# First attention: K's stack read by three DMAs of 32 partitions, Q projected a half batch sooner, scatters issued batch by batch

**Profiler page.** The page is one execution under the profiler, slowest core; times in us unless marked ns, Lnnn a source line. Parts: engine busy times, 40 slices in busy tenths (PEclk is TensorE's granted clock), DMA queues, the critical chain, the costliest instruction groups (busy, mean ns, idle before and its releaser), DMA issues.

```text
span 1199.2 us, 23123 instructions
## 1 busy us (share of the span) xinstructions
PE 970.8 (81%) x8011; PEld 890.7 (74%) x8011; DVE 703.5 (59%) x1996; ACT 529.2 (44%) x1171; POOL 469.5 (39%) x475
## 2 busy tenths in 40 slices
PE   3579897898888852999999937673599999999994
PEld 3567786786677742999999925453499999999994
DVE  5345574566556562666665536776567767777251
ACT  2466685776766742454444313230233333342120
POOL 3112225124222133444444367355354555544322
PEclk8798898989889875999999979885699999999997
DMA  5997988769677306565666566532434454433101
GB/s 133 158 234 188 180 157 180 150 138 159 136 141 144 75 24 176 158 175 158 159 192 173 156 192 195 178 108 77 170 87 104 115 140 103 119 98 85 18 4 19
DMA packets 108340, 160.53 MB, mean 134 GB/s; under 512 B 11568, under 2 KB 96272, under 8 KB 106288
## 3 DMA queue, kind: packets, MB, share of 16 engines
q1 hardware_dynamic: 97856, 140.66, 48.6%
q0 software_dynamic: 10352, 18.15, 6.2%
HBM read 104.94 MB, written 54.87 MB: 133 GB/s over the span
## 4 chain that ended last, share of the span: by engine, by line
PE 56%; DVE 15%; issue 8%; DMA 7%; POOL 5%; ACT 4%; SPq 2%; another core or an unknown queue 1%; ACTq 0%; DVEq 0%; POOLq 0%
PE ps L278 39%; PE ps L392 6%; PE ps L404 4%; DMA y_scratch<-YY 3%; PE ps L384 3%; DVE HTH L1236 2%; ACT PP L715 2%; POOL gth L1520 2%; DMA k_scratch<-KHL 1%; POOL rs L1406 1%; DVE WL L874 1%; PE ps L618 1%; PE ps L355 1%; DVE XN L1076 1%
## 5 line engine op out<-in xcount | busy, mean ns | idle before, releaser
L278 PE MATMUL ps<-XGH,WH 128*128 128x280 f32 (+1 forms) x768 | 222.9, 290 | 16.1 <-DVE XGL L1222 14.2
L278 PE MATMUL ps<-XGL,WH 128*128 128x280 f32 (+1 forms) x768 | 223.2, 291 | 0.0
L278 PE MATMUL ps<-XGH,WL 128*128 128x280 f32 (+1 forms) x768 | 222.9, 290 | 0.0
L1475 POOL TENSOR_TENSOR HTL<-GT,HTH 128x280 fp32r<-128x280 f32 x128 | 127.6, 997 | 240.2 <-DVE HTH L1236 240.2
L1122 DVE CUSTOM_DVE_ANT_0 NS<-ps,negm 112x375 f32<-112x375 f32 x256 | 138.1, 545 | 138.6 <-PE ps L384 129.5
L715 ACT ACTIVATE PP<-NS,MN 112x375 f32<-112x375 f32 x256 | 156.3, 611 | 14.3 <-DVE MN L1122 13.9
L278 PEld LDWEIGHTS ps<-XGH,WH 128*128 128x128 f32 x768 | 148.1, 193 | 19.2 <-DVE XGL L1222 15.9
L278 PE MATMUL ps<-WH,HTH 128*112 128x256 f32 x568 | 161.8, 285 | 0.3 <-POOL HTL L1475 0.3
L278 PE MATMUL ps<-WL,HTH 128*112 128x256 f32 x568 | 159.4, 281 | 0.0
L278 PE MATMUL ps<-WH,HTL 128*112 128x256 f32 x568 | 159.4, 281 | 0.0
L392 PE MATMUL ps<-cst,PP 112*125 112x112 f32 x768 | 143.6, 299 | 18.2 <-ACT PP L715 12.8
(11 more groups left out here) (213 smaller groups left out, 1854.6 us busy)
## 6 DMA issues: line engine op xcount, KB each, us to landing
WG<-in_v SPq DMA_DIRECT2D x48, 512.0 KB
KST<-k_scratch SPq DMA_DIRECT2D x96, 188.0 KB, 6.0
WG<-in_w SPq DMA_DIRECT2D x32, 512.0 KB
k_scratch<-KHL SPq DMA_DIRECT2D x64, 188.0 KB
CT<-in_ctx_t SPq DMA_DIRECT2D x32, 375.0 KB, 8.5
xg_scratch<-zero SPq DMA_DIRECT2D x8, 1289.8 KB
CN<-in_ctx_n SPq DMA_DIRECT2D x16, 375.0 KB
QST<-q_scratch SPq DMA_DIRECT2D x48, 112.0 KB, 10.1
```

Source lines behind the costliest of these rows:

```text
L278: m = e.matmul(out_ap, l, r, start=n == 0, stop=n == len(steps) - 1)
L1475: e.tensor_tensor(HTL[:, f, cols], GT[:, gi % 3, :], HTH[:, f, cols], ALU.subtract).then_inc(hl_pool[layer], 1)
```

**Old kernel.**

| what | value |
|---|---|
| median of 3 runs (lowest, highest) | 1199.12 us (1195.75, 1202.1) |
| profiled execution: its time, its span | 1201.14 us, 1199.2 us |
| mean granted TensorE clock | 0.895 of full speed |
| busy: PE, DVE, ACT, POOL | 970.8, 703.5, 529.2, 469.5 us |
| DMA | 160.53 MB, mean 134 GB/s |
| attention 0, first to last score matmul | 43.96 to 426.29 us |

**Reference program.**

```
x = x + xattn(layernorm(x), ctx, wq, wk, wv, wo)      # 16 batches, 112 rows, 375 keys, 16 heads of 16
x = x + moe_gelu(layernorm(x), top 2 of 8 experts)     # capacity 560 rows per expert, F = 1024
x = x + attention(layernorm(x), ctx, ctx, mask)        # one head of width 256
x = x + moe_swiglu(layernorm(x), top 2 of 8 experts)   # sparse mixer routing
```

**Change tried.** K's stack has another row order: the terms lie over each other in blocks of 32 partitions (even head's 16 rows, then odd head's), so three DMAs of 32 partitions and 376 KB read it. Q's stack follows that order, still in six DMAs of 16 partitions. Q of pair 1, with the rows of batches 2 and 3, is projected before the loop; in the loop the rows and Q of the next pair are projected in odd batches (b = 1, 3, ..., 11), with `q_lo` at head 1 of the following even batch. There the pair's stack is needed two batches later. SP writes and reads Q at the head of its even iterations. The memsets of `QST` go from POOL to DVE, one ahead of everything, one before the loop; POOL's other memsets come ahead of its first reciprocal roots. Four loads of expert weights (`sp_chunk`, 512 KB each) go from SP's start to its iteration 6. `pool_scatter` takes a batch instead of a chunk, and a chunk's four batches are put at heads 6, 11, 13 and 15 of the batch that had all eight DMAs.

```diff
-KTERMS, QTERMS = (0, 0, 1), (0, 1, 0)
+KTERMS, QTERMS = (0, 1, 0), (0, 0, 1)
...
@@ pe_attention0
             for g in range(2):
                 project_k(1, g)
+            for b in (2, 3):
+                project_x(b)
+            project_q(1)
...
-                    if b % 2 == 0 and h in (9, 10):
-                        project_x(b + 2 + h - 9)
-                    if b % 2 == 0 and h == 15:
-                        project_q(b // 2 + 1)
+                if b % 2 and b + 3 < B:
+                    if h in (9, 10):
+                        project_x(b + 3 + h - 9)
+                    if h == 15:
+                        project_q(b // 2 + 2)
...
@@ pool_attention0
-                if b >= 3 and h == 6 and ends_chunk(b - 3) is not None:
-                    pool_scatter(e, 0, ends_chunk(b - 3))
+                if b >= 3 and h in (6, 11, 13, 15) and ends_chunk(b - 3) is not None:
+                    b0, nb = CHUNKS0[ends_chunk(b - 3)]
+                    i = (6, 11, 13, 15).index(h)
+                    if i < nb:
+                        pool_scatter(e, 0, b0 + i)
...
@@ stack_k
-                stack(KST[:, b % 2], k_d.ap()[b % 2], KTERMS, d_kst[b % 2])
+                for t in range(3):
+                    e.dma_start(KST[32 * t:32 * t + 32, b % 2].bitcast(F32).rearrange("p j n -> p (j n)"),
+                                k_d.ap()[b % 2, :, KTERMS[t]].rearrange("r j n -> r (j n)")).then_inc(d_kst[b % 2], 16)
...
@@ sp_attention0
             for b in range(B):
+                if b and b % 2 == 0 and b + 2 < B:
+                    write_q(b // 2 + 1)
+                    stack_q(b // 2 + 1)
                 if b + 4 < B:
                     context(b + 4)
                 if b + 2 < B:
                     write_k(b + 2)
-                    if b % 2 == 0:
-                        write_q(b // 2 + 1)
                     stack_k(b + 2)
-                    if b % 2 == 0:
-                        stack_q(b // 2 + 1)
```

More of the change, by code:

```diff
@@ L37 @@
 NG = 8
[L41 to L42 removed]
+KTERMS, QTERMS = (0, 1, 0), (0, 0, 1)
+K_LANDED, Q_LANDED = 16 * 3, 16 * 2 * 3
 ROWS_KQ = 96
@@ L736, in act_attention0 @@
                 k_hi(1, g)
+            for b in (2, 3):
+                x_hi(b)
+            q_hi(1)
             for b, h in batch_order():
@@ L742, in act_attention0 @@
                     head_exp(n - 2)
-                if b % 2 and b + 1 < B and h == 0:
+                if b and b % 2 == 0 and b + 2 < B and h == 0:
                     q_hi(b // 2 + 1)
@@ L1148, in x_added @@
                 dve_stats(e, 2 + b % 2, b, var2)
+            e.memset(QST[:, 0].bitcast(F32), 0.0).then_inc(stack_z, 1)
             weights_lo(0)
@@ L1165, in dve_attention0 @@
             e.tensor_scalar(negm[:], negm[:], -1.0, None, ALU.mult).then_inc(negm_done, 1)
+            for b in (2, 3):
+                stats1(b)
+            e.memset(QST[:, 1].bitcast(F32), 0.0).then_inc(stack_z, 1)
             context_lo(1)
+            for b in (2, 3):
+                dve_normed(e, b % 2, b, rs1, b + 1, xn1)
             for g in range(2):
                 k_lo(1, g)
+            for b in (2, 3):
+                x_lo(b)
+            q_lo(1)
             routes = []
@@ L1173, in dve_attention0 @@
                     head_min(n - 1)
-                if b % 2 and b + 1 < B and h == 1:
+                if b and b % 2 == 0 and b + 2 < B and h == 1:
                     q_lo(b // 2 + 1)
@@ L1410, in pool_normed, with pool_scatter @@
             e.tensor_scalar(XN[:, b, 0:D], X[:, b, :], st2[:, i, 0:1], rs[:, i:i + 1], ALU.subtract, ALU.mult).then_inc(xn_sem, 1)
-        def pool_scatter(e, layer, c):
-            b0, nb = (CHUNKS0, CHUNKS1)[layer][c]
-            dst, bound, wd, slots = ((xg_d, ROWS, D, d_sc), (xg2_d, ROWS2, RW, d_sc))[layer]
+        def pool_scatter(e, layer, b):
+            dst, bound, wd = ((xg_d, ROWS, D), (xg2_d, ROWS2, RW))[layer]
+            c = next(i for i, (b0, nb) in enumerate((CHUNKS0, CHUNKS1)[layer]) if b0 <= b < b0 + nb)
             e.wait_ge((r_dest, q1_dest)[layer], c + 1)
-            if c == 0:
+            if b == 0:
                 if layer == 0:
@@ L1420, in pool_scatter @@
                     e.wait_ge(d_z2, 16 * 2 * E)
[L1421 to L1428, removed]
+            for d in range(2):
+                n = 2 * (B * layer + b) + d
+                if n >= 8:
+                    e.wait_ge(d_sc[n % 8], 16 * (n // 8))
+                e.indirect_dma_start(
+                    out=dst.ap()[0:bound, :], out_offset=bass.IndirectOffsetOnAxis(ap=dest[:, d, b:b + 1], axis=0),
+                    in_=XN[:, b, 0:wd], in_offset=None, bounds_check=bound - 1, oob_is_err=False).then_inc(d_sc[n % 8], 16)
         def pool_attention0(e):
@@ L1445, in pool_attention0 @@
             e.memset(zero[:, :, RW_ID:RW_ID + 1], 1.0).then_inc(setup, 1)
+            for b in range(2):
+                pool_rsqrt(e, b, b + 1, var1, rs1)
             e.memset(XN[:, :, RW_ID:RW], 0.0).then_inc(tok, 1)
@@ L1449, in pool_attention0 @@
             e.tensor_copy(XN[:, :, RW_ID].bitcast(I32), toki[:]).then_inc(tok, 1)
+            for b in (2, 3):
+                pool_rsqrt(e, b % 2, b + 1, var1, rs1)
             for b, h in batch_order():
[L1451 to L1456, removed]
+                if b + 2 < B and h == 9:
+                    context_lo(b + 2)
+                if b % 2 and b + 3 < B and h in (4, 5):
+                    pool_rsqrt(e, h - 4, b + h, var1, rs1)
+                    pool_normed(e, h - 4, b + h - 1, rs1, xn1)
                 if 1 <= b <= B and h == 10:
@@ L1530, in pool_attention1 @@
                 if 0 <= t - 18 < B and ends_chunk1(t - 18) is not None:
-                    pool_scatter(e, 1, ends_chunk1(t - 18))
+                    b0, nb = CHUNKS1[ends_chunk1(t - 18)]
+                    for b in range(b0, b0 + nb):
+                        pool_scatter(e, 1, b)
         def pool_overflow_loads(e, j):
@@ L1593, in spread @@
                                 halves[32 * m:32 * m + 32].bitcast(F32).rearrange("p t g n -> p (t g) n")).then_inc(landed, 16)
[L1595 to L1602, removed]
             def write_k(b):
@@ L1627, in stack_q @@
                     e.wait_ge(qk_done, 2 * H * (p - 1))
-                stack(QST[:, p % 2], q_d.ap()[p % 2], QTERMS, d_qst[p % 2])
+                for up in range(2):
+                    for t in range(3):
+                        p0 = 32 * t + 16 * up
+                        e.dma_start(QST[p0:p0 + 16, p % 2, up].bitcast(F32).rearrange("p j n -> p (j n)"),
+                                    q_d.ap()[p % 2, HD * up:HD * up + HD, QTERMS[t]].rearrange("d j n -> d (j n)")).then_inc(d_qst[p % 2], 16)
             def cleared(dst, wd, pitch, ex):
@@ L1647, in sp_attention0 @@
             e.dma_start(negm[:], mask).then_inc(d_mask, 16)
-            rows(2, 4, d_x1)
+            rows(2, 6, d_x1)
             write_k(0)
+            stack_k(0)
             write_q(0)
-            stack_k(0)
             stack_q(0)
@@ L1665, in sp_attention0 @@
             e.dma_start(bms[:], bmask).then_inc(d_small, 16)
-            for n in range(NSTG):
-                sp_chunk(e, n)
+            rows(6, B, d_x2)
             e.wait_ge(setup, 5)
@@ L1675, in sp_attention0 @@
                     write_k(b + 2)
[L1676 to L1677 removed]
                     stack_k(b + 2)
[L1679 to L1682 removed]
+                if 1 <= b <= E // 2:
+                    for ex in (2 * b - 2, 2 * b - 1):
                         cleared(xg_d, D, CAP, ex).then_inc(d_z, 16)
[L1684 to L1685 removed]
+                if 5 <= b < 5 + E:
+                    cleared(xg2_d, RW, CAPX, b - 5).then_inc(d_z2, 16)
+                if b == 6:
+                    for n in range(NSTG):
+                        sp_chunk(e, n)
             for n in range(NSTG, NSTG + NR0):
```

23 lines of the change are left out of this document (10 added, 13 removed).

**Outcome.** The kernel now needs 3.1% less time.

The changed kernel takes 1161.37 us (median of 10 runs, 1157.43 to 1165.63). The kernel before takes 1196.17 us in the same sitting (10 runs); the ratio is 0.9694, with a 95% interval of 0.9667 to 0.9720. The forecast was 1158 of 1199.1, a ratio of 0.966, and its range began at 1143 and ended at 1177. The profiled execution took 1160.79 us, its span is 1159.0 us, and the mean granted clock rose from 0.895 to 0.907. By the ratio the change won 36.7 us of 1199, by the profiled executions 40.2; the one of the kernel before (1201.14 us) lies 5.0 above that sitting's median.

A forecast was written before the change was run, and what follows sets the result against it. TensorE's work, idle time and clock in attention 0 were taken as the bound. Terms 9.0 + 18.6 + 11.2 + 2.0 + 0 = 40.8 us off 1201.1 left 1160.3; the median, 2.0 lower, gave 1158 us, range 1143 to 1177.

The forecast's parts named there:

- Term 1: Before attention 0's first head: long memsets moved and K's stack faster, first minimum 9.0 us sooner.
- K's rate: Reads of K's stack into 32 partitions: twice the 124 GB/s of 16 partitions, 4.65 us a stack.
- no faster: Rival: K's stack lands no faster in three DMAs, 9 us less won, 1167 us; chance 0.10.
- Term 2: Score matmuls' waits for stacks at first heads of even batches in attention 0: all 18.6 us go.
- Term 3: Half clock behind the waits that start batches 2, 4, 8 and 12: 4 x 2.8 = 11.2 us go.
- term 4: Attention 0's loop: six odd batches have a pair's projection where seven even ones had it, 2.0 us less.
- Term 5: Scatters in batches 6, 10 and 14: eight cost about 8 us, one each, so spreading them brings no change.
- One us each: Price of a scatter in attention 0: eight cost about 8 us, the same when spread.
- scatters meet Q's stack: Rival: Q's stack lands beside the six scatters and holds them and TensorE, 14 us more, 1172 us; chance 0.16.
- only moves ahead as a whole: Everything behind attention 0: starts sooner, with no change of its own.

The follow-up runs named there:

- K in six DMAs: The changed kernel with K's stack read by six DMAs of 16 partitions again, in the new row order: 1173.77 us, 0.9759 to the kernel before.
- K in three DMAs alone: The kernel before with only the new row order in both stacks and K's stack read by three DMAs of 32 partitions: 1173.13 us, ratio 0.9756.
- pairs in the gaps: The changed kernel with scatters two at a time, each pair released by the end of a P·V group: 1140.03 us, 0.9478 to the kernel before.
- the memsets alone: The kernel before with only QST's memsets on VectorE and VV's ahead of GpSimd's roots: 1195.73 us, ratio 0.9959.
- pairs on the groups: The changed kernel with scatters in pairs, released by the copies that also release a P·V group: 1149.95 us, 0.9569 to the kernel before.

**Why the prediction came out near, term by term.**

The total was 3.4 us off (4.4 by the ratio), but not because every term was right. In the two profiled executions the span fell by 40.2 us; attention 0's last score matmul came 46.3 us sooner. Set out by batches:

| term | forecast | measured |
|---|---|---|
| 1, start (first score matmul) | -9.0 | -10.1 |
| 2, waits for the stacks | -18.6 | -17.3 |
| 3, slow clock behind them | -11.2 | -14.8 |
| 4, one projection fewer | -2.0 | -1.4 |
| 5, scatters | 0 | -4.2 |
| not forecast: routing counts | 0 | +1.4 |
| sum to the end of attention 0 | -40.8 | -46.4 (the span to there: -46.3) |
| what follows attention 0 | 0 | +6.1 |

**Term 1.** The chain held at each step: norm 0.42 us, K's write at 12.00 (12.7 forecast), stack read at 17.23 (17.9), landed at 24.57 (24.6), Q's low half last. The step that rests on the memsets is shown by the kernel with them alone. The Trainium skill has the rule behind it (SBUF — State Buffer, "Who interferes with whom"): a tensor_scalar of VectorE can take the port pair that it shares with GpSimd, and whichever comes second is blocked for the whole instruction of the other. The trace agrees that the norm is held, 7.48 us beside GpSimd's memsets and 0.42 without them, and it is held longer than one instruction: the three memsets of the earlier trace rows stand back to back, and the norm ends 0.15 us behind the last.

**K's rate.** I took twice 124 GB/s, 4.65 us a stack. The three reads land 1.6 to 1.9 us apart (21.07, 22.95, 24.57), so it is about 5.3. The Trainium skill's second column for 32 partitions (SBUF — State Buffer, "Door 1: The DMA port swizzle") has about 218 GB/s as the limit for large transfers, and the 220 of the stretch agrees with that better than with the 189 that I cited. The rival "no faster" was priced at 9 us; K in six DMAs measures 7.8.

**Term 2** missed just the wait in batch 2. I placed its K at 73 and its start at 75; K landed at 74.48 and the head could have run 1.3 us sooner. What the working doesn't say is that Q's earlier place isn't needed for most of it: with K in three DMAs alone, five of the six waits are gone as well.

**Term 3 was too small, term 4 too large.** I split batch 4's extra 4.8 us into 2.0 for the projection and 2.8 for the clock. A batch with a projection takes 21.0 at full clock, so it costs 1.4 to 1.5, not 2.0: beside Q's 1.34 the four transposes cost next to nothing. The rest is the clock's: 3.4, 3.5, 4.1 and 3.8 in batches 2, 4, 8 and 12 of the kernel before (24.4, 24.5, 25.1 and 24.8 us). K in six DMAs shows the same 4.1 in a batch without a projection, where nothing needs to be split.

**Term 5 failed in its mechanism.** "One us each" was read from three bursts of equal length, in which length and number can't be told apart. In the change the first two pairs cost 4.9 and 3.4 us, and the third, which meets no group, holds nothing; the bursts of six cost 5.1, 4.6 and 5.7. So a scatter of a pair costs from nothing to 2.4 us, one of a six 0.8 to 1.0. The price hangs on whether a P·V group falls among them: none of twelve pairs in the gaps costs anything. With the quiet batches now known, the scatters of the kernel before cost 8.7, 9.5 and 9.7 us (27.9, not the 8 each that I took) and those of the change 23.7; the 4.2 between them is a gain that I had at nothing. The rival that scatters meet Q's stack falls too: two of the pairs in the gaps (176.04 and 260.85 us) are issued beside the reads of a stack of Q (from 176.50 and 262.19) and cost nothing, and batches 14 and 15 of the change, whose scatters begin at 342.69, behind Q's last stack (read from 317.11), pay 5.7.

**Routing counts.** The rows of the next pair now have their low halves (`x_lo`, heads 11 and 12) in odd batches, and there the counts of a chunk stand (batches 5, 9 and 13). Over quiet batches of their kind these three take 1.6, 3.3 and 0.8 us in the change, where before they took 2.3, 1.0 and 1.0 (the waits behind them left out). TensorE's counts wait in batches 5 and 9 for a bank that `x_lo` frees:

```profile
PE ps L303 <- DVE XL L1109: 2.2, 2, 1.2
```

It is a wait that a moved step made, and I had counted only those that it removed. The net loss is in batch 9, whose clock is 0.93; that its clock falls because of this wait isn't shown, as batch 5 has the wait and 1.00.

**What follows attention 0.** I said that it "only moves ahead as a whole". Experts 0 took 3.0 us more and experts 1 2.9. The change needn't be the reason: in the profile of the kernel with the memsets alone these phases take 6.0 and 3.0 more than in that of the kernel before, and over all ten profiles they lie between 204.0 and 210.1, and 312.5 and 316.5 us. The profile of before is the shortest in both. Whether that is one lucky execution, or TensorE's clock (0.92 in the first 20 us of experts 0 before, 0.86 after), stays open.

So the forecast was near by luck: 5.5 us too little in attention 0 met 6.1 us that the profiles show behind it.

**What to carry to other kernels.**

A cost read from bursts of one length is no price per instruction: look at which instruction of the other engine falls among them, then move the burst past it. When two edits remove one wait, price each alone as well, since the second may be worth little. For a step that is moved, read what stands at its new place on every engine (here a PSUM bank), not only what leaves the old one.

**What was not expected of the hardware.**

TensorE's completions were held while GpSimd issued indirect scatters, but in attention 0 only if a P·V group (matmuls of 125x32 weights, 24 records in 0.78 us) ran at the time: 1.1 to 1.8 us for a pair in the kernel with pairs on the groups, up to 8 us in a burst of eight. Matmuls for scores, V and K run beside the pairs in the gaps with at most 0.8 us of it. TensorE goes on starting matmuls meanwhile; what is late is the news to the other engines. In attention 1, other matmuls are late by 2 to 3 us in a burst of scatters too. What is held there isn't shown: the Trainium skill says that TensorE waits for no other engine's port (SBUF — State Buffer, "Who interferes with whom"), so by that rule it isn't a port of SBUF, and no run here tells the queue, the write to PSUM and the semaphore apart.
